# Routing of three batches in slots of the last batch's attention, and six of sixteen row tiles dispatched there

## The diff under test

Routing buffers become shared memory (`dual`) that outlives the first phase, laid over the token and projection weights, which are dead once the last batch's projections are done. Batches 0 and 1 of `h` and the attention's output are loaded 20 slots ahead of the last batch's first slot, batch 2 at its slot 30. Sums, statistics, normalising, the choice of experts (in eight stages), counts and weights of batches 0 to 2, and the placing of batches 0 and 1, are put into its slots by number; TensorE and ScalarE get matching pieces. Tiles 0 to 5 are copied and scattered there. The second phase begins with placing batch 2, routes batch 3 and dispatches tiles 6 to 15. The turned rows of batches 0 to 2 go to HBM and are loaded back for the shared expert. There are two copy buffers instead of three, and the weighing moves behind the routing of batch 3.

```diff
+    STAGED = 3
+    HOSTED = 6
...
+        ACT_SHARED = (9, 11, 13, 14)
...
+    def link(dve, ins):
+
+        step[0] += 1
+        ins.then_inc(route, 1)
+        dve.wait_ge(route, step[0])
...
+    def choose(dve, g, stage):
...
+    def scatter(pool, t, js):
+        pool.wait_ge(id_sb, t + 1)
+        pool.wait_ge(xc_sb, 2 * t + 2)
+        pool.wait_ge(slot_sb, group_of[t] + 1)
+        for j in js:
+            nc.gpsimd.indirect_dma_start(
+                xs[:, :], bass.IndirectOffsetOnAxis(slot[:, t, j:j + 1].bitcast(U32), 0),
+                xc[t % XB][:, j, :], None).then_inc(xc_out[t % XB], 16)
+    def copies(act, t, part_):
+        m, js = rows[t], slice(TOPK // 2 * part_, TOPK // 2 * (part_ + 1))
...
+        LAST = SLOTS * (B - 1)
+        FIRST_LOAD = LAST - 20
+        SUM_AT = ((0, 1, 2, 3), (4, 7, 8, 9), (52, 53, 54, 55))
+        SCALE_AT = (4, 10, 56)
+        NORM_AT = ((5, 6), (13, 14), (58, 61))
+        TURN_AT = ((6, 7, 9, 12), (15, 27, 28, 29), (59, 60, 62, 63))
+        LOGIT_AT = (13, 30, 64)
+        LOAD2_AT = 30
+        CHOOSE_AT = ((16, 17, 18, 19, 20, 21, 22, 23), (33, 34, 35, 36, 38, 39, 41, 42), (66, 67, 68, 69, 70, 71, 72, 73))
+        COUNT_AT = (24, 45, 74)
+        WEIGHTS_AT = (25, 47, 79)
+        RANK_AT = (26, 46)
+        PAGES_AT = ((28, 29), (48, 49))
+        PLACE_AT = ((31, 32), (50, 51))
+        SCATTER_AT = [33 + 5 * t for t in range(HOSTED)]
...
 # first phase, GpSimd
+                t, k = divmod(sl - LAST - SCATTER_AT[0], 5)
+                if 0 <= t < HOSTED - 1 and k < TOPK // 2:
+                    if k == 0:
+                        tag(pool, t)
+                    scatter(pool, t, range(2 * k, 2 * k + 2))
+            tag(pool, HOSTED - 1)
+            scatter(pool, HOSTED - 1, range(TOPK))
...
 # first phase, VectorE, last in each slot
+                if sl in staged_at:
+                    staged(*staged_at[sl])
...
 # second phase, GpSimd
-            for t in range(NT - 1):
+            for t in range(HOSTED, NT - 1):
+                if t == HOSTED + 1:
+                    for g in range(STAGED, B + 1):
+                        row_scale(pool, g)
...
 # second phase, ScalarE
-            for g in range(B + 1):
-                a, z = groups[g]
-                copies(a)
-                shared(g)
-                if g + 2 < B:
-                    sigmoid(g + 2)
-                for t in range(a + 1, z):
-                    copies(t)
+            for t in (HOSTED, HOSTED + 1):
+                copies(act, t, 0)
+                copies(act, t, 1)
+            for t in range(XT * STAGED, NT):
+                turned(t)
+            sigmoid(B - 1)
+            for t in range(HOSTED + 2, NT - 1):
+                copies(act, t, 0)
+                copies(act, t, 1)
+                if t in ACT_SHARED:
+                    shared(ACT_SHARED.index(t))
...
 # second phase, VectorE
+            placing(STAGED - 1)
...
+            weigh(dve, 0)
             for g in range(NG2):
-                choose(g)
-                count(g)
-                if g:
-                    add_shared(g - 1)
-                pages(g)
-                place(g)
-                weigh(g)
+            for g in range(STAGED, NG2):
+                for k in range(8):
+                    choose(dve, g, k)
+                count(dve, g)
+                placing(g)
+                weights(dve, g)
+            for g in range(NG2):
+                add_shared(g)
+                if g:
+                    weigh(dve, g)
+            add_shared(NG2)
...
 # second phase, SyncE: rows of the first pages are read after
-            sp.wait_ge(sup_ps, (B + 1) * NS)
+            sp.wait_ge(sdown_ps, NT)
+            sp.wait_ge(cmb_sb, NG2)
```

More of the change, by code:

```diff
@@ L72, in vit_layer @@
     head_dram = nc.dram_tensor("head_scratch", [2, 2, NG, HG, 2, HS, 4, S], F32, kind="Internal").ap()
+    STAGED = 3
+    HOSTED = 6
+    POOL_C2 = 10
+    NTI = PAGES
+    IDW = D
+    WC = DC * I + D
+    ROUND = 8388608.0
+    NG2 = B
+    XB = 2
+    NX2 = 4
+    GT = XT + 1
+    groups = [(XT * b, XT * (b + 1)) for b in range(B)] + [(NT - 1, NT)]
+    routed = groups[:B - 1] + [(XT * (B - 1), NT)]
+    group_of = [min(t // XT, B - 1) for t in range(NT)]
+    rows = [P] * (NT - 1) + [B]
+    row0 = [b * T + P * i for b in range(B) for i in range(XT)]
@@ new lines, in vit_layer, with part @@
+    h2_in = (h2_in0, h2_in1, h2_in2, h2_in3, h2_in4)
+    xc_out = (xc_out0, xc_out1)
+    TOKEN_W, X_RAW, V_W = 12550, XT * D * E, 2 * NR * H * VD
+    SHARED_W = TOKEN_W + X_RAW + V_W // 2
+    ident = top.enter_context(nc.sbuf_tensor("ident", [P, P], F32))
+    dual = top.enter_context(nc.sbuf_tensor("dual", [P, SHARED_W], F32))
+    used = [0]
+    def part(n):
+        used[0] += n
+        return dual[:, used[0] - n:used[0]]
+    work = part(NX2 * D + 5 * GT * NX)
+    x2 = work[:, 0:NX2 * D].rearrange("p (k d) -> p k d", d=D)
@@ new lines, in vit_layer @@
+    grids = work[:, NX2 * D:].rearrange("p (w t e) -> p w t e", w=5, e=NX)
+    score = grids[:, 0:2, :, :]
+    sfc, eq, move = (grids[:, 2 + k, :, :] for k in range(3))
+    rest = part(GT * NX).rearrange("p (t e) -> p t e", e=NX)
+    rk = part(GT * NX)
+    sdall = part(NT * NX).rearrange("p (t e) -> p t e", e=NX)
+    cmball = part(NT * NX).rearrange("p (t e) -> p t e", e=NX)
+    picked = part(NT * NX // 2).bitcast(BF16).rearrange("p (t e) -> p t e", e=NX)
+    before_g = part(NG2 * NX // 2).bitcast(BF16).rearrange("p (g e) -> p g e", e=NX)
@@ new lines, in vit_layer @@
+    ends = part(NG2 * NX).rearrange("p (g e) -> p g e", e=NX)
+    new, lastp, base_new, base_old, room, one_row, in_group, bias = (part(NX) for _ in range(8))
+    lower = part(G * G).rearrange("p (a b) -> p a b", b=G)
+    rw_raw = part(D)
+    rw_t = part(DC * NX).rearrange("p (c n) -> p c n", c=DC)
+    g1, g2, gc = (part(GT * G).rearrange("p (t g) -> p t g", g=G) for _ in range(3))
+    top8 = part(GT * TOPK).rearrange("p (t j) -> p t j", j=TOPK)
+    wsum = part(GT)
+    rst6 = part(NT * 6).rearrange("p (t k) -> p t k", k=6)
@@ new lines, in vit_layer, with o_first @@
+    rmv = part(NT * 2).rearrange("p (t k) -> p t k", k=2)
+    rrs, nmr, half = (part(NT) for _ in range(3))
+    xc0 = part(TOPK * XW)
+    acc2 = part(XT * D).rearrange("p (t d) -> p t d", d=D)
+    room_at, room_end = used[0], TOKEN_W
+    used[0] = TOKEN_W
+    x2_first = [part(DC * XT * P) for _ in range(2)]
+    acc = part(NT * D).rearrange("p (t d) -> p t d", d=D)
+    xc = [xc0.rearrange("p (j n) -> p j n", j=TOPK), None]
+    def o_first(g):
+        return x2_first[g % 2].rearrange("p (t d) -> p t d", d=D)
@@ new lines, in x2t_first, with rows_of, clear_routing @@
+    def x2t_first(g):
+        return x2_first[g % 2].rearrange("p (c n) -> p c n", c=DC)
+    def rows_of(t):
+        return acc2[:, t - 2 * XT, :] if 2 * XT <= t < 3 * XT else acc[:, t, :]
+    step = [0]
+    def link(dve, ins):
+        step[0] += 1
+        ins.then_inc(route, 1)
+        dve.wait_ge(route, step[0])
+    def clear_routing():
+        nc.vector.memset(rmv, 1.0).then_inc(clear_sb, 1)
+        nc.vector.memset(have[:, 0, :], 0.0).then_inc(clear_sb, 1)
+        nc.vector.memset(score[:, :, XT, :], 1.0).then_inc(clear_sb, 1)
+        nc.vector.memset(lastp, 0.0)
+        nc.vector.memset(one_row, 1.0)
@@ new lines, in add_rows, with row_stats, row_moments, row_norm @@
+    def add_rows(dve, t, src):
+        m = rows[t]
+        own = rows_of(t)[0:m, :]
+        nc.vector.tensor_tensor(own, own, src, ALU.add).then_inc(sum_sb, 1)
+    def row_stats(dve, t):
+        dve.wait_ge(sum_sb, t + 1)
+        nc.vector.bn_stats(rst6[0:rows[t], t, :], rows_of(t)[0:rows[t], :]).then_inc(rst_sb, 1)
+    def row_moments(dve, t):
+        dve.wait_ge(rst_sb, t + 1)
+        nc.vector.bn_aggr(rmv[0:rows[t], t, :], rst6[0:rows[t], t, :]).then_inc(rmv_sb, 1)
+    def row_norm(dve, g, t):
+        dve.wait_ge(rmv_sb, groups[g][1])
+        dve.wait_ge(rrs_sb, g + 1)
+        if t >= NX2:
+            dve.wait_ge(x2_ps, t - NX2 + 1)
+        n = rows[t]
+        nc.vector.tensor_scalar(x2[0:n, t % NX2, :], rows_of(t)[0:n, :], rmv[0:n, t, 0:1], rrs[0:n, t:t + 1],
+                                ALU.subtract, ALU.mult).then_inc(x2_sb, 1)
+        nc.vector.scalar_tensor_tensor(out=nmr[0:n, t:t + 1], in0=rmv[0:n, t, 0:1], scalar=-1.0,
+                                       in1=rrs[0:n, t:t + 1], op0=ALU.mult, op1=ALU.mult).then_inc(nmr_sb, 1)
@@ new lines, in row_scale, with over @@
+    def row_scale(pool, g):
+        a, z = groups[g]
+        pool.wait_ge(rmv_sb, z)
+        nc.gpsimd.tensor_scalar(rrs[:, a:z], rmv[:, a:z, 1], LN_EPS, None, ALU.add).then_inc(rveps_sb, 1)
+        pool.wait_ge(rveps_sb, g + 1)
+        nc.gpsimd.tensor_tensor(rrs[:, a:z], rrs[:, a:z], half[:, a:z], ALU.pow).then_inc(rrs_sb, 1)
+    def choose(dve, g, stage):
+        a, z = routed[g]
+        k, m = z - a, P
+        def over(ap, n):
```

(272 more changed lines are left out.)

572 lines of the change are left out of this document (205 added, 367 removed).

## The program it belongs to

```python
h = tok(x)                                   # gated token projection, class token put in front
h = h + attn(layernorm(h))                   # differential attention, 16 heads x 16, causal
xf = layernorm(h)                            # 2052 rows
s = sigmoid(xf @ router_w.T); sfc = s + bias # 64 experts in 8 groups
# the 4 best groups by the sum of their top two, then the 8 best experts; weights normalised, times 2.5
for e in range(64):
    acc += c[:, e] * (relu(xf @ up_w[e])**2 @ down_w[e])
out = h + acc + relu(xf @ shared_up_w)**2 @ shared_down_w
```

## The kernel as it stood

| what | us |
|---|---|
| median of three runs | 1359.54 (1353.45 to 1361.36) |
| profiled execution, own time | 1359.51 |
| its span | 1357.7 |
| TensorE busy | 1036.5 (76%) |
| VectorE busy | 841.2 (62%) |
| ScalarE busy | 731.0 (54%) |
| GpSimd busy | 417.4 (31%) |

### One profiled run, no edit

One profiled execution on the slowest core, in us unless ns is written; L12 is line 12 of the kernel. 1 busy time (PEld: TensorE's weight loads), 2 busy tenths in 40 slices (PEclk: granted clock), 3 DMA queues, 4 the chain that ended last, 5 costly groups with the idle time before them and its releaser, 6 DMA issues. The chain is left out here.

```text
span 1357.7 us, 22695 instructions
## 1 busy us (share of the span) xinstructions
PE 1036.5 (76%) x6216; PEld 752.1 (55%) x6216; DVE 841.2 (62%) x2345; ACT 731.0 (54%) x2199; POOL 417.4 (31%) x428
## 2 busy tenths in 40 slices
PE   5888889889888998898987647542527999878780
PEld 5646655677546775466745434331315777666660
DVE  3236875777867668677678458777203444456666
ACT  2146756656666565657767313332316777666670
POOL 1000120111111102111011222777754666555560
PEclk8799998899988999888978666776759999999995
DMA  9195436833357244481211087222238565666655
GB/s 220 43 316 185 145 114 210 276 97 127 98 192 261 90 126 125 142 280 50 78 48 47 9 253 248 103 106 104 107 116 291 155 181 175 205 211 190 194 167 187
DMA packets 158757, 212.84 MB, mean 157 GB/s; under 512 B 33566, under 2 KB 113061, under 8 KB 156610
## 3 DMA queue, kind: packets, MB, share of 16 engines
q1 hardware_dynamic: 140962, 174.94, 41.4%
q0 software_dynamic: 15392, 34.72, 7.0%
q10 hardware_dynamic: 2312, 2.10, 0.5%
HBM read 110.37 MB, written 109.66 MB: 162 GB/s over the span
## 5 line engine op out<-in xcount | busy, mean ns | idle before, releaser
L554 ACT ACTIVATE pr<-ps,negm 128x128 f32<-128x128 f32 (+3 forms) x512 | 266.1, 527 | 198.2 <-DVE negm L783 196.4
L783 DVE TENSOR_REDUCE negm<-ps 128x2 f32<-128x256 f32 (+3 forms) x256 | 209.2, 817 | 85.6 <-PE ps L971 84.5
L1314 POOL DMA_INDIRECT y_rows<-x2t x192 | 189.6, 988 | 129.4 <-issue 65.4
L969 PE MATMUL ps<-k,q 128*128 128x128 f32 (+3 forms) x512 | 183.0, 417 | 33.5 <-ACT pr L554 26.2
L432 POOL TENSOR_TENSOR ysq<-y 128x512 f32<-128x512 f32 (+1 forms) x20 | 20.7, 1037 | 579.7 <-DVE y L737 579.7
L1379 ACT COPY hsh<-wres 128x512 f32 x192 | 118.8, 619 | 64.4 <-issue 58.6
L792 DVE SCALAR_TENSOR_TENSOR pr<-pr,coef 128x128 f32<-128x128 f32 (+3 forms) x256 | 149.3, 584 | 2.3
L1303 POOL DMA_INDIRECT x_pages<-wres,slot x128 | 125.5, 981 | 63.6 <-issue 34.0
L969 PEld LDWEIGHTS ps<-k,q 128*128 128x128 f32 x512 | 107.5, 212 | 62.6 <-ACT pr L554 41.4
L1795 PE MATMUL ps<-hsh,hid 128*128 128x256 f32 x384 | 126.9, 413 | 17.7 <-DVE hid L1641 12.9
L544 ACT COPY att_t<-ps 128x128 f32<-128x128 f32 (+3 forms) x256 | 111.3, 435 | 35.0 <-PE ps L981 17.2
(11 more groups left out here) (269 smaller groups left out, 1772.5 us busy)
## 6 DMA issues: line engine op xcount, KB each, us to landing
x_pages<-empty_row SPq DMA_DIRECT2D x48, 544.0 KB, 4.7
x2t<-x_pages SPq DMA_DIRECT2D x192, 128.5 KB
head_scratch<-qs SPq DMA_DIRECT2D x32, 512.0 KB, 3.9
head_scratch<-ks SPq DMA_DIRECT2D x32, 512.0 KB, 4.3
q<-head_scratch SPq DMA_DIRECT2D x128, 128.0 KB, 2.7
k<-head_scratch SPq DMA_DIRECT2D x64, 256.0 KB, 3.3
xraw<-in_x_dram SPq DMA_DIRECT2D x4, 2048.0 KB, 10.4
wsh<-y_rows SPq DMA_DIRECT2D x6, 1024.0 KB, 5.4
```

The costliest lines, as they stand in the source:

```text
L554: e = nc.scalar.activation(pr[:, n % 2, m, po[i]:po[i] + nk], score_view(i)[:, m, :], ACT.Exp, bias=negm[:, n % 2, i, m:m + 1], accum_out= ...
L783: nc.vector.tensor_reduce(negm[:, n % 2, i, :], score_view(i), AX_X, ALU.max, negate=True).then_inc(max_sb, 1)
L969: nc.tensor.matmul(dst[:, m, :], q4[:, n % QB, m, P * i:P * (i + 1)], k4[:, n % QB, 0:nk], start=True, stop=False)
L1314: nc.gpsimd.indirect_dma_start(ys[:, :], bass.IndirectOffsetOnAxis(xg[:, u, IDW:IDW + 1].bitcast(U32), 0), y[:, i % WB, :], None, bounds_c ...
```

## Measured

Faster: a run takes 4.7% less time than it did.

| | before | after |
|---|---|---|
| median, us | 1360.45 (1353.45 to 1361.76) | 1294.24 (1293.18 to 1298.56) |
| ratio to before, 95% interval | 1 | 0.9529 (0.9489 to 0.9569) |
| span of the profiled execution, us | 1357.7 | 1291.4 |

What follows compares the result with a forecast made beforehand. The prediction took GpSimd's queue of scatters between attention and the page loop as the limit: 1359.5 - 113 (gain) + 35 (slots) + 8 (drain) + 4 (loads, shared expert) = 1293.5 us; predicted 1293 us, range 1262 to 1328 us.

Steps and rivals of the forecast that it cites:

- GpSimd's queue is the limit, 1.28 us for each scatter; 80 of them and their landing gain 113 us: Between attention and page loop: 80 scatters take 103 us, landing about 3 us; loop starts at 898 instead of 1011 us.
- The first scatter goes 5 us after the phase starts: Second phase's start: tiles 6 and 7 need no routing, so the first scatter goes about 5 us in, near 787 us.
- Batch 3's routing and the weighing hide behind the scatters: Second phase: some 50 us of routing hides behind tiles 6 to 11 (62 us); weighing, 104 operations of 0.28 us, mostly fits.
- VectorE pays in the slots: 58 us of work, 38 us of idle, 35 us longer: Last batch's 64 score slots: 58 us of added VectorE work meets some 38 us of scattered idle, making them 35 us longer.
- The drain costs 8 us more: Drain behind the last batch's slots: 15 us of staged VectorE work there was taken to cost 8 us.
- Weight loads and the shared expert cost 4 us: Second phase: weight loads beside the scatters and the shared expert between ACT's copies may cost 4 us more.
- The way to end slower: TensorE's clock falls to 0.5 when it has less to do: In attention's end, 73 us staged work adds serially, TensorE's clock drop from 0.77 adds 50 us: about 1370 us; slower 0.03.

## Review

### Why the prediction was right, and which terms were off

The kernel went from 1360.45 to 1294.24 us, ratio 0.9529 (0.9489 to 0.9569). **The main cause:** GpSimd's queue of scatters, which set when the page loop could start, lost 48 of its 128 entries behind attention and the routing ahead of its first one (53 us from the phase's start before, 3.6 us after). The routing did not become cheaper. It was paid in attention's last 64 slots, at 35 us for 51 us of VectorE's work, because VectorE there had some idle time and became the limit, and at 11 us in the drain behind them, where attention's last products run out.

The profiled spans differ by 66.3 us, and the sum closes within rounding: the last batch starts 5.6 us earlier, its slots take 35.3 us more, the drain 11.4 us more, the second phase up to the first page read 110.8 us less (223.9 to 113.1 us), and the page loop to the end 3.3 us more.

- **GpSimd's queue is the limit, 1.28 us for each scatter; 80 of them and their landing gain 113 us.** Right. First to last they took from 832.1 to 939.5 us and landed in 2.1 us; the gain was 110.8 us. With routing still staged but all 128 scatters left in the second phase, the kernel took 1353.74 us, ratio 0.9989 (0.9954 to 1.0024): the 48 scatters were worth 62 us, and staging the routing alone just paid for itself. The page reads also wait for the shared expert, whose last product on TensorE ended at 936.1 us, 5.5 us before the first read. It moves with the queue: with all 128 scatters in the phase it ended at 996.0 us, 7.9 us before the first read.
- **The first scatter goes 5 us after the phase starts.** It took 3.6 us.
- **Batch 3's routing and the weighing hide behind the scatters.** Right. Batch 3's slots were written at 875.2 us, 47 us into the phase, the weighing ended at 940.5 us, 1.1 us before the first page read, and GpSimd waited for neither:

```profile
POOL x_pages L377 <- issue: 24.3, 71, 2.9
POOL wres L1703 <- POOLq L389: 7.3, 1, 7.3
POOL x_pages L377 <- POOL wres L369: 1.1, 4, 0.3
```

  These are GpSimd's waits from 828 to 945 us: in total, times, longest. The 7.3 us stand ahead of the phase's first instruction. Behind it only GpSimd's own issue gaps are left, 0.3 us for each scatter, beside 2.9 us ahead of the first. The chain of waits runs through the shared expert on TensorE for much of this stretch; by the waits, the scatters' queue was not held up by it.

- **VectorE pays in the slots: 58 us of work, 38 us of idle, 35 us longer.** The 35 us held (35.3), the two sizes under it were off: the work came to 51.2 us (169.08 less 117.83) and the idle to 32.5 us, of which 16.5 us stayed idle. The prediction let 15 us stay idle, as the idle lies scattered and TensorE is itself busy; that size was picked and not worked out, and after the change TensorE was not the limit there. That VectorE sets the pace was shown by dosing. With 19.1 us more of VectorE's work in the staged slots they took 19.7 us longer (whole kernel 1311.86 us, 18.9 us more by the ratios); with 7.3 us more of TensorE's work they took 0.5 us longer; without the copies and scatters, 1.1 us less.
- **The drain costs 8 us more.** Mis-sized: it cost 11.4 us. With batch 2's choice moved behind the drain, the drain gave 6.1 us of them back. The rest lies where TensorE waits for batch 2's turned rows and computes its logits at a granted clock of 0.52, 6.1 us ahead of the next attention output, which comes 5.6 us later than before. That place is read from the traces; no run moved the logits.
- **Weight loads and the shared expert cost 4 us.** No row stood behind this term. The second phase gained 2.2 us less than the 113 us; whether the loads and the shared expert caused that was not tried.
- **The way to end slower: TensorE's clock falls to 0.5 when it has less to do.** It did not happen in the slots. TensorE's busy share there fell from 83% to 77% and the granted clock from 0.85 to 0.81. With 19.1 us more of VectorE's work in the slots the clock there was 0.72, at the same busy share of 77%.
- **Not foreseen:** the earlier start of the last batch (596.1 against 601.7 us; 597.0 to 598.5 us in the four other kernels) and 3.3 us in the page loop. Their causes were not tried.

That 1293 us came within 2 us of the measured 1294.24 us is in part luck. The drain (3.4 us over), the smaller gain (2.2 us) and the page loop (3.3 us) went against the forecast, and the 5.6 us of the earlier start and the 4 us set aside made up for them.

The page DMA: Bandwidth & Descriptors of the Trainium skill, section SWDGE vs HWDGE vs iDMA, says that GpSimd's cores compute the descriptors of its DMAs in software. The trace agrees in that a scatter of 128 rows keeps GpSimd busy for 0.96 us by the median, in the slots as in the second phase.

### What to carry to other kernels

A queue that stands between two phases is worth moving entry by entry into the phase ahead, where its engine is idle: 48 scatters cost about 1 us in the slots and saved 62 us behind them. The serial work that feeds it is not free in that way. Its price is the part that the host stage's fullest engine can't hide, so add the busy time of that engine first (78% to 91% here) and expect some of its idle time to stay unused. When a step is moved to where a queue has slack, follow every engine that waits for its successors too: 6 us won in the drain turned into a wait of 10.6 us on GpSimd, for statistics that stood behind the moved step.

### What the hardware showed unexpectedly

Scatters issued while VectorE was 91% busy were hardly slower. The 48 in attention's last slots (40 of them) and in the drain behind (8) averaged 1.02 us (25.1 and 24.1 us in two groups of 24), the 80 in the second phase 0.99 us, with the same median of 0.96 us:

```profile
L377 POOL DMA_INDIRECT x_pages<-dual x24 | 25.1, 1045 | 20.1 <-ACT dual L386 13.2 <-issue 6.3 <-POOL dual L369 0.6
L377 POOL DMA_INDIRECT x_pages<-v_second,dual x24 | 24.1, 1003 | 7.3 <-issue 6.4 <-POOL v_second L369 0.9
```

The page SBUF — State Buffer of the Trainium skill, section SBUF: two separate sides, warns that VectorE operations in a two-port mode lock GpSimd out of the port through which it writes descriptors. By that rule scatters beside such operations should be held up; in this trace they averaged 0.04 us more, 2 us in all. The profile does not tell which of VectorE's operations ran in such a mode, and no kernel here was built to provoke it.
